# Four feed-forward blocks on one core: the first Silu steps moved ahead of the second batch's rstd, router exponential and routing

## The chip, the cores and the metric

The kernel runs on one NeuronCore of a Trainium2 chip. Times are device microseconds (us) of one execution of the whole program, from launch to end. TensorE (PE) multiplies matrices; ScalarE (ACT) evaluates activation functions, each of which needs its table loaded; VectorE (DVE) and GpSimd (POOL) do elementwise work; SyncE (SP) starts most DMAs. Each engine works through its own queue in order, and semaphores make one wait for another.

## The reference

A network of four layers acts on x, two batches of 512 tokens of 128 features. Each layer adds an attention and then a feed-forward of the normalised x:

```
x = x + xattn_i(layernorm(x), ctx)        # i = 0..3, four kinds of attention
x = x + ffn_i(layernorm(x))

layernorm(x) = (x - mean(x)) / sqrt(var(x) + 1e-5)

ffn_0: gates = softmax(x @ gate_w.T), the best 2 of 8 experts keep theirs, xs = gate * x
       y = sum_e (silu(xs @ w1[e].T + b1[e]) @ w2[e].T + b2[e]) * (xs @ w3[e].T + b3[e])
       + silu(x @ sw1.T) * (x @ sw2.T) @ sw3.T                  # shared part, width 256
ffn_1: gates = softmax, best 4 of 8, renormalised; experts of width 64, shared part of width 256
ffn_2: sigmoid gates, best 1 of 7 (tokens are sorted by expert), shared part of width 352
ffn_3: sigmoid gates, best 2 of 16, renormalised; experts of width 64, shared part of width 128, biases
       each expert: gate * ((silu(x @ w1.T) * (x @ w3.T)) @ w2.T)
```

## The kernel before

Everything lies feature-major in SBUF: 128 features on the partitions, 512 tokens of one batch along the free axis. Five engine programs are written out by hand, one block each (sync, gpsimd, tensor, scalar, vector), with semaphores between them. There is no planner: the order in each queue is the order of the calls in that block.

**Layer norm of a batch c.** TensorE multiplies by a centring matrix (`center`, L581). ScalarE squares and copies the result (`squares`, L1224 and L1225). TensorE takes the mean of the squares (`mean`, L586). ScalarE computes rstd as Exp(-0.5 Ln) (`deviation`, L1230 and L1231). VectorE multiplies (`normalise`, L1549), which gives xn. ScalarE rounds xn to an upper half (`upper_x`, L1294) and VectorE takes the lower half (`lower_x`, L1779), since each large product is made from three matmuls: upper and lower weights times the upper half (L730, L731) and upper weights times the lower half (L734).

**Routing of a batch.** TensorE computes the logits (`logits`, L743). VectorE prepares them (`router_in`, L1707 and L1708, or L1713 and L1715). ScalarE takes the exponential (`router`, L1289). VectorE then does five parts (`router`): probabilities, largest, choose (L1696, L1698), weigh (L1742, or L1753 to L1757) and gate_halves (L1762, L1763). TensorE transposes the gates (`turn_gates`, L754) and VectorE copies them to `gateT` (`turned_gates`, L1774).

**Steps.** A feed-forward goes through steps (tile k, batch c): all tiles of the first batch, then all of the second. Feed-forward 0 has 2 tiles and so 4 steps, feed-forward 1 has 6 tiles and 12 steps, feed-forward 3 has 9 tiles and 18 steps. A step n is: TensorE's gate and up products (`gate_in`, `up_in`), ScalarE's Silu (L1316), VectorE's multiplication (L1827 or L1829), for an expert's tile a broadcast of its gate by TensorE (`gates_out`, L797) and its multiplication by VectorE (L1838), ScalarE's upper half (L1323), VectorE's lower half (L1794, `rest`) and TensorE's `down`. In TensorE's queue `down` of step n-2 stands behind the gate and up products of step n. Products of step n wait for the Silu and the multiplication of step n-2 or n-1, whose PSUM banks they take over.

After the 4 steps of feed-forward 0 come its eight experts (`experts0`), 16 steps with queues of their own: gate broadcast (L962), copy and sign of it (L1376, L1379), products, scaling by VectorE (L1951, L1956), Silu and upper half (L1388, L1390), lower half by GpSimd (L516), output product, two VectorE operations (L1964, L1971) and an addition by GpSimd (L525).

The calls marked `late` take the second batch's layer norm into the feed-forward: it can start only when the attention's last tile is added. Exp and Ln are in one activation table, Silu and Sign in another. ScalarE's `preload_act_table_set` loads a table where it is called; elsewhere a load is placed by the compiler ahead of the first function that needs it, as the Silu table is at L1316 in each of the four feed-forwards.

`keep_busy(n, b)` (L571) makes n products of constants into bank b that nobody reads.

## Time and profile before

| | |
|---|---|
| median of 3 runs | 496.14 us (495.43 to 497.12) |
| the profiled execution | 494.43 us, of which the span from first to last instruction is 492.5 |
| mean granted TensorE clock | 0.974 of full speed |
| busy share of the span | TensorE 90%, VectorE 65%, ScalarE 47%, GpSimd 27% |
| feed-forward 0 with its experts | from about 77 to 156 us of the span |
| feed-forward 1 | from about 193 to 235 us |
| feed-forward 3 | from about 422 to 491 us |

The times of the profile count from the span's start. A group by line gives the count, the busy time, the mean of one and the idle time of the engine just ahead of them, with what ended it. The chain that ended last is followed back from the last instruction, at each step to what released it.

### The profile page before, as it was taken

What the parts mean: (1) busy time and instruction counts of PE and PEld (TensorE: products, weight loads), DVE (VectorE), ACT (ScalarE), POOL (GpSimd) and SP (SyncE); (2) the same over time, 40 slices, a digit from 0 to 9 for tenths busy, and PEclk for the clock granted to TensorE, in tenths of its full rate; (3) what the DMA queues carried; (4) which work ended last, traced back from release to release, by engine and by line L of the source; (5) the groups of instructions that cost most, each with busy time, mean ns of one, the idle gap of its engine ahead of it and who ended that gap; (6) DMA issues with size and microseconds to landing.
All of it is one profiled execution on the core that took longest, in us unless ns stands there. A gap on an engine that the chain in (4) does not pass through costs nothing.

```text
span 492.5 us, 6134 instructions
## 1 busy us (share of the span) xinstructions
PE 442.8 (90%) x1970; PEld 271.9 (55%) x1987; DVE 319.6 (65%) x690; ACT 231.8 (47%) x395; POOL 132.6 (27%) x135
## 2 busy tenths in 40 slices
PE   5788988898998798999998999898869999989996
PEld 2457875555554475665655566687323333456663
DVE  1887725799979775776357375555135576678675
ACT  4044534576763544544511445332037787454442
POOL 0398910067868730007100014143100000000000
PEclk9999999999998999999899989999899999999999
DMA  8812100000000620000000703100100000000000
GB/s 302 337 49 60 54 3 0 1 1 0 1 0 0 236 66 0 1 1 0 1 0 1 317 7 89 34 16 23 44 0 0 0 0 2 0 1 1 0 21 23
DMA packets 10865, 20.84 MB, mean 42 GB/s; under 512 B 1460, under 2 KB 9143, under 8 KB 10306
## 3 DMA queue, kind: packets, MB, share of 16 engines
q1 hardware_dynamic: 10130, 19.38, 11.3%
q0 software_dynamic: 704, 1.06, 0.7%
q8 instruction: 17, 0.28, 0.2%
q14 instruction: 14, 0.11, 0.1%
HBM read 18.86 MB, written 2.91 MB: 44 GB/s over the span
## 4 chain that ended last, share of the span: by engine, by line
PE 62%; DVE 17%; ACT 8%; issue 6%; POOL 4%; DMA 2%; DVEq 0%; SPq 0%; POOLq 0%; PEldq 0%; ACTq 0%
PE ps L730 7%; PE ps L734 6%; PE ps L731 6%; PE ps L661 4%; PE ps L581 3%; PE ps L571 3%; PE ps L1163 3%; PE ps L586 2%; PE ps L1081 2%; PE ps L907 2%; PE ps L928 2%; PE ps L908 2%; POOL xT L525 2%; PE ps L797 2%; PE ps L743 2%
## 5 line engine op out<-in xcount | busy, mean ns | idle before, releaser
L571 PE MATMUL ps<-w_base 128*128 128x512 bf16 x217 | 54.2, 391 | 1.7 <-issue 0.5
L730 PE MATMUL ps<-xnh,wh 128*128 128x512 f32 x112 | 50.1, 447 | 3.4 <-DVE arena L1829 2.1
L734 PE MATMUL ps<-xnl,wh 128*128 128x512 f32 x112 | 44.5, 397 | 0.0
L731 PE MATMUL ps<-xnh,wl 128*128 128x512 f32 x112 | 44.2, 395 | 0.0
L1323 ACT ACTIVATE hidh<-arena 128x512 fp32r<-128x512 f32 x40 | 25.2, 630 | 34.5 <-DVE arena L1838 30.7
L571 PEld LDWEIGHTS ps<-w_base 128*128 128x128 bf16 x234 | 22.5, 101 | 32.7 <-issue 12.8
L516 POOL TENSOR_TENSOR hidl<-arena,hidh 128x512 fp32r<-128x512 f32 x16 | 22.1, 1384 | 48.4 <-ACT hidh L1390 47.7
L661 PE MATMUL ps<-context,arena 128*128 128x144 f32 (+2 forms) x240 | 32.1, 285 | 0.8 <-DVE arena L1587 0.8
L661 PEld LDWEIGHTS ps<-context,arena 128*128 128x128 f32 (+1 forms) x240 | 29.9, 189 | 2.4 <-ACT arena L1251 1.7
L493 POOL TENSOR_TENSOR wl<-stage,wh 128x384 fp32r<-128x384 f32 x28 | 30.4, 1085 | 2.2
L1224 ACT ACTIVATE sq<-ps 128x512 f32<-128x512 f32 x16 | 9.5, 596 | 43.1 <-PE ps L581 43.1
L1794 DVE TENSOR_TENSOR hidl<-arena,hidh 128x512 fp32r<-128x512 f32 x40 | 27.6, 689 | 2.9 <-ACT hidh L1323 1.6
L730 PEld LDWEIGHTS ps<-xnh,wh 128*128 128x128 f32 x112 | 21.2, 189 | 14.8 <-issue 9.6
L730 PE MATMUL ps<-hidh,wh 128*128 128x512 f32 x56 | 25.8, 461 | 3.3 <-DVE arena L1964 1.9
L491 POOL CAST wh<-stage 128x384 fp32r<-128x384 f32 x28 | 14.5, 517 | 52.6 <-PE ps L734 47.4
L1549 DVE TENSOR_TENSOR xn<-xn,rstd 128x512 f32<-128x512 f32 x16 | 11.8, 738 | 25.2 <-ACT rstd L1231 25.2
L581 PE MATMUL ps<-xT,w_base 128*128 128x512 f32 x32 | 21.1, 763 | 7.3 <-DMA w_base<-in_base 5.4
L1838 DVE TENSOR_TENSOR arena<-ps,arena 128x512 f32<-128x512 f32 x24 | 16.5, 689 | 13.4 <-PE ps L797 13.4
L1263 ACT ACTIVATE arena<-arena 128x1232 f32<-128x1232 f32 (+1 forms) x16 | 15.5, 971 | 19.7 <-POOL arena L504 19.6
L734 PE MATMUL ps<-hidl,wh 128*128 128x512 f32 x56 | 23.3, 415 | 1.1 <-POOL hidl L516 0.5
L731 PEld LDWEIGHTS ps<-xnh,wl 128*128 128x128 f32 x112 | 21.3, 190 | 5.1 <-issue 1.7
L734 PEld LDWEIGHTS ps<-xnl,wh 128*128 128x128 f32 x112 | 21.3, 190 | 5.0
(304 smaller groups left out, 969.4 us busy)
## 6 DMA issues: line engine op xcount, KB each, us to landing
stage<-in_units SPq DMA_DIRECT2D x35, 192.0 KB, 4.4
arena<-in_w SPq DMA_DIRECT2D x1, 2464.0 KB, 9.2
w_heads<-in_heads SPq DMA_DIRECT2D x1, 1676.0 KB, 8.5
w_heads<-in_w SPq DMA_DIRECT2D x1, 1344.0 KB, 7.2
w_heads<-in_dft SPq DMA_DIRECT2D x1, 1280.0 KB, 5.9
sorted_x<-in_slots SPq DMA_DIRECT2D x1, 910.0 KB, 10.2
arena<-sorted_x SPq DMA_DIRECT2D x1, 585.0 KB, 4.5
w_a<-in_a SPq DMA_DIRECT2D x1, 580.0 KB, 8.7
```

The source lines that it names most:

```text
L493: nc.gpsimd.tensor_tensor(wl[:, u % RING, :], stage[:, v % STAGED, :], f32(wh[:, u % RING, :]), ALU.subtract).then_inc(unstaged, 1)
L516: nc.gpsimd.tensor_tensor(hidl[:, n % 3, :], hid[:, n % 3, :], f32(hidh[:, n % 3, :]), ALU.subtract).then_inc(X["hl"], 1)
L571: mm(bank(b), idle_rows[:, 0:P], idle_rows[:, 4 * P:8 * P], start=True, stop=True)
L581: mm(bank(ln_bank(i, c)), w("base", "center"), xT[:, c, :], start=True, stop=True).then_inc(ln_xc, 1)
L661: ins = mm(ps[:, 7, SUMS:SUMS + P + heads], probT[0:rows, t % 2, j, :], vblk[0:rows, j, t // TPC, 0:P + heads], start=(j == 0), stop=(j == ...
L730: mm(o, unit_part(wh, u, n), hi, start=start, stop=False)
L731: mm(o, unit_part(wl, u, n), hi, start=False, stop=False)
L734: return mm(o, unit_part(wh, u, n), lo, start=False, stop=stop)
L1263: nc.scalar.activation(score[:, t % 3, 0:heads * S2], score[:, t % 3, 0:heads * S2], ACT.Exp).then_inc(s["prob"], 1)
L1323: nc.scalar.activation(hidh[:, m % 3, :], hid[:, m % 3, :], ACT.Copy).then_inc(s["hh"], 1)
L1794: v_.tensor_tensor(hidl[:, n % 3, :], hid[:, n % 3, :], f32(hidh[:, n % 3, :]), ALU.subtract).then_inc(s["hl"], 1)
L1838: v_.tensor_tensor(hid[:, n % 3, :], bank(4 + g % 2), su[:, n % 2, :], ALU.mult).then_inc(s["h"], 1)
```

## The change

In feed-forwards 0, 1 and 3 the work is reordered:

- **ScalarE.** After the first batch's router exponential the Silu table is loaded by hand and the second batch's squares are taken; then the steps begin. After the upper half of step 0 comes a load of the Exp table, the second batch's Ln and Exp, and a load of the Silu table. The upper half of the second batch's xn follows there in feed-forward 0, one step later in 1 and 3. Its router exponential, again between two loads (`late_router`), comes after step 3's turn in 1 and 3, and in feed-forward 0 within the experts, between the second gate copy and the first hidden Silu.
- **VectorE.** The second batch's normalisation comes after step 1, its `router_in` and `lower_x` ahead of step 2 (feed-forward 0) or 3. The five routing parts go to steps 4, 4, 5, 5, 6 in feed-forward 1 (0 to 4 before), to steps 4, 5, 6, 7, 7 in feed-forward 3 (1 to 5 before), and one step later in the experts. The first batch's transposed gates are copied after step 0's multiplication in 0 and 3, and ahead of it in 1.
- **TensorE.** `up_in` of step 0 comes ahead of the second batch's mean; four fillers follow the mean; the ten fillers of step 2 go; the second batch's logits move from step 1 to ahead of step 2 or 3. The second batch's gate transposes move to step 7 (1) and 8 (3), and one step later in the experts. Ahead of feed-forward 3 fourteen fillers become five.

```diff
+        ROUTED_AT = {1: {4: (0, 1), 5: (2, 3), 6: (4,)}, 3: {4: (0,), 5: (1,), 6: (2,), 7: (3, 4)}}
+        TURNED_AT = {1: 7, 3: 8}
...
 # tensor, ffn
-                    if i in (1, 3) and n == ENDS[i][second][0] - 1:
+                    if n == TURNED_AT.get(i):
                         turn_gates(i, second)
+                    if late and n == (2 if i == 0 else 3):
+                        logits(i, second)
...
-                    if late and n == 2:
-                        keep_busy(10, 5)
                     if n < N:
                         gate_in(n)
+                        up_in(n)
                         if late and n == 0:
                             mean(FFN_LN[i], second)
-                        up_in(n)
+                            keep_busy(4, 5)
                     if n == 1:
-                        if late:
-                            logits(i, second)
...
 # tensor, experts0
-                    if n == 4:
+                    if n == 5:
                         turn_gates(0, 1)
...
 # tensor, slots (ahead of feed-forward 3)
                 center(7, 0)
-                keep_busy(14, 3)
+                keep_busy(5, 3)
                 mean(7, 0)
...
 # scalar
+            def late_router(i, c):
+
+                nc.scalar.preload_act_table_set(EXP_SET)
+                router(i, c)
+                nc.scalar.preload_act_table_set(SILU_SET)
...
                     router(i, first)
-                    if late:
-                        squares(FFN_LN[i], second)
-                        deviation(FFN_LN[i], second)
-                        upper_x(i, second)
-                    router(i, second)
+                    nc.scalar.preload_act_table_set(SILU_SET)
+                    squares(FFN_LN[i], second)
...
+                    if late and n == 1:
+                        nc.scalar.preload_act_table_set(EXP_SET)
+                        deviation(FFN_LN[i], second)
+                        nc.scalar.preload_act_table_set(SILU_SET)
+                    if late and n == (1 if i == 0 else 2):
+                        upper_x(i, second)
+                    if late and i > 0 and n == 3:
+                        late_router(i, second)
...
 # scalar, experts0
+                    if n == 1:
+                        late_router(0, 1)
                     if n >= 1:
                         hidden(n - 1)
...
 # vector, ffn
                     router(i, first)
-                    if late:
-                        normalise(FFN_LN[i], second)
+                    if i == 1:
+                        turned_gates(i, first)
+                for n, (k, c) in enumerate(steps):
+                    if late and n == (2 if i == 0 else 3):
                         router_in(i, second)
                         lower_x(i, second)
-                    turned_gates(i, first)
-                for n, (k, c) in enumerate(steps):
-                    if i in (1, 3):
-                        router(i, second, n - ROUTED_FROM[i])
-                    if i in (1, 3) and n == turns - 1:
+                    for part in ROUTED_AT.get(i, {}).get(n, ()):
+                        router(i, second, part)
+                    if n == TURNED_AT.get(i):
                         turned_gates(i, second)
...
+                    if late and n == 1:
+                        normalise(FFN_LN[i], second)
+                    if n == 0 and i in (0, 3):
+                        turned_gates(i, first)
...
 # vector, experts0
-                    router(0, 1, n)
-                    if n == 5:
+                    if n >= 1:
+                        router(0, 1, n - 1)
+                    if n == 6:
                         turned_gates(0, 1)
```

## Rows read from the trace of the kernel before

**Rows 1.** The page: busy time of each engine; shares of the chain that ended last.

```profile
PE 442.8 (90%) x1970; PEld 271.9 (55%) x1987; DVE 319.6 (65%) x690; ACT 231.8 (47%) x395; POOL 132.6 (27%) x135
...
PE 62%; DVE 17%; ACT 8%; issue 6%; POOL 4%; DMA 2%; DVEq 0%; SPq 0%; POOLq 0%; PEldq 0%; ACTq 0%
```

**Rows 2.** Timeline, ScalarE and VectorE, feed-forward 0: start, us, engine, line [idle before <-releaser].

```profile
78.46 0.60 ACT L1224 ACTIVATE sq<-ps 128x512 f32<-128x512 f32 x1 [1.72 <-PE ps L581]
...
80.76 0.60 ACT L1230 ACTIVATE rstd<-ps 128x512 f32<-128x512 f32 x1 [1.22 <-PE ps L586]
...
82.78 0.63 ACT L1294 ACTIVATE xnh<-xn 128x512 fp32r<-128x512 f32 x1 [0.76 <-DVE xn L1549]
...
84.30 0.68 DVE L1779 TENSOR_TENSOR xnl<-xn,xnh 128x512 fp32r<-128x512 f32 x1
...
84.41 0.23 ACT L1289 ACTIVATE logit<-logit 128x32 f32<-128x32 f32 x1 [1.00 <-DVE logit L1708]
...
84.66 1.28 ACT L1316 ACT_TABLE_LOAD   x1
...
85.95 1.08 ACT L1316 ACTIVATE arena<-ps 128x512 f32<-128x512 f32 x2
```

**Rows 3.** Timeline, TensorE, feed-forward 0.

```profile
84.43 2.11 PE L571 MATMUL ps<-w_base 128*128 128x512 bf16 x9
...
87.42 0.47 PE L730 MATMUL ps<-xnh,wh 128*128 128x512 f32 x1 [0.88 <-DVE arena L1829]
...
87.96 0.39 PE L734 MATMUL ps<-xnl,wh 128*128 128x512 f32 x1
```

**Rows 4.** Groups by line, ScalarE: count, busy us, mean ns, idle before.

```profile
L1316 ACT ACT_TABLE_LOAD x4 | 5.1, 1283 | 0.1
```

**Rows 5.** Timeline, ScalarE, experts of feed-forward 0.

```profile
97.19 0.59 ACT L1379 ACTIVATE arena<-ps 128x512 f32<-128x512 f32 x1
...
97.67 0.72 ACT L1388 ACTIVATE arena<-arena,w_ffn 128x512 f32<-128x512 f32 x1
```

**Rows 6.** Timeline, GpSimd, TensorE and VectorE, experts of feed-forward 0.

```profile
99.13 1.30 POOL L516 TENSOR_TENSOR hidl<-arena,hidh 128x512 fp32r<-128x512 f32 x1 [35.03 <-ACT hidh L1390]
...
100.56 0.42 PE L734 MATMUL ps<-hidl,wh 128*128 128x512 f32 x1
...
106.89 1.27 DVE L1762 CAST gates<-gates 128x32 fp32r<-128x32 f32 x1
```

**Rows 7.** Timeline, TensorE, feed-forward 1.

```profile
202.85 0.47 PE L730 MATMUL ps<-xnh,wh 128*128 128x512 f32 x1 [0.94 <-DVE arena L1829]
...
219.35 0.47 PE L730 MATMUL ps<-xnh,wh 128*128 128x512 f32 x1 [0.30 <-DVE arena L1829]
```

**Rows 8.** Timeline, VectorE, choosing in feed-forward 1: first and last of nine operations.

```profile
204.48 0.08 DVE L1696 MATCH_VALUE_LOAD taken<-top,routed 128x8 f32 x1
...
205.16 0.19 DVE L1698 TENSOR_TENSOR gate_mask<-taken,routed 128x32 f32<-128x32 f32 x1
```

**Rows 9.** Timeline, TensorE and ScalarE, feed-forward 3.

```profile
423.00 3.19 PE L571 MATMUL ps<-w_base 128*128 128x512 bf16 x14
...
423.69 0.59 ACT L1225 ACTIVATE xn<-ps 128x512 f32<-128x512 f32 x1
...
426.02 1.02 PE L586 MATMUL ps<-sq,w_base 128*128 128x512 f32 x2
...
440.34 0.47 PE L730 MATMUL ps<-xnh,wh 128*128 128x512 f32 x1 [1.01 <-DVE arena L1827]
...
457.79 0.48 PE L730 MATMUL ps<-xnh,wh 128*128 128x512 f32 x1
```

**Rows 10.** TensorE's waits (us, times, longest), then stretches of 4 us with granted clock (PEclk).

```profile
PE ps L947 <- DMA arena<-token_y: 1.8, 1, 1.8
...
352.00:356.00 4.00, 3.57 (x11) 1.76 (x12) 1.38 (x2) 0.45 (x1) 0.00 (x0) 0.76 0.07 22
...
356.00:360.00 4.00, 3.58 (x10) 1.11 (x8) 0.00 (x0) 2.10 (x5) 0.00 (x0) 0.81 0.00 0
```

More of the change, by code:

```diff
@@ L373, in program @@
         ENDS = {i: step_ends(i) for i in range(4)}
-        ROUTED_FROM = {1: 0, 2: 3, 3: 1}
+        ROUTED_AT = {1: {4: (0, 1), 5: (2, 3), 6: (4,)}, 3: {4: (0,), 5: (1,), 6: (2,), 7: (3, 4)}}
+        TURNED_AT = {1: 7, 3: 8}
         GROUP = {i: gate_groups(i) for i in range(4)}
@@ L1784, in ffn @@
                 first, second = ORDER[FFN_LN[i]]
-                turns = ENDS[i][second][0]
-                assert i in (0, 2) or turns >= ROUTED_FROM[i] + 5
                 def rest(n):
```

## Prediction

> **What bounds the kernel now.** I read the page first. TensorE is busy for 90% of the span and holds 62% of the chain that ended last, and ScalarE is busy for under half of it [rows 1]. The small waits at the start of the feed-forwards lie on the chain, so I read the timeline of each engine there.
>
> In feed-forward 0 ScalarE takes the second batch's Ln and Exp at 80.76, its upper half at 82.78, the router exponential at 84.41, the Silu table at 84.66, and only then the first two Silus at 85.95 [rows 2], behind everything that concerns the second batch. TensorE meanwhile fills the time with keep-busy products and still waits 0.88 for VectorE's first multiplication, which follows the Silu; step 2 begins at 87.42 and its third product at 87.96 [rows 3]. From there on it runs nearly without a gap. Feed-forward 1 shows the same wait ahead of its step 2 at 202.85 [rows 7]. Feed-forward 3 begins its step 2 at 440.34 [rows 9]. So about 3 us of each start is this wait, and the question is what the second batch's later rstd costs in its place.
>
> **Durations I add with.** A table load takes 1.28 and the next activation starts 0.01 after it [rows 2, 4]. A PSUM read on ScalarE takes 0.60, 0.49 when another follows [rows 2]; a copy to the upper half takes 0.63 [rows 2]. From rstd to the start of the upper half is 0.76, which is VectorE's normalisation [rows 2]. From xn (82.75) to the end of the lower half (84.30 + 0.68 = 84.98) is 2.23, through the logits and the router's first two steps [rows 2]. One 512-column matmul costs 2.11/9 = 0.23, a gate or up product (three of them) 0.70 [rows 3].
>
> **Feed-forward 0, shared tiles: +1.3.** The new first Silu load stands ahead of the second batch's squares, where ScalarE was idle for 1.72 waiting for the centred batch [rows 2]; 1.28 fits into that and costs nothing. TensorE does gate and up of step 0, the mean, four keep-busy products and then step 1; the mean still ends near 80.7, so gate 1 ends at 82.4. Silu 1 ends at 83.05 and the upper half of step 0 at 83.6. Now come load, Ln, Exp: rstd is ready at 83.6 + 1.28 + 0.60 + 0.66 = 86.2, against 82.0 before. xn is there at 86.9. Nothing is left for TensorE in that time, because in its queue the second batch's logits stand ahead of step 2: it idles from 83.6 (after the first batch's gate transposes) to 87.0, and the ten fillers that covered this place are gone. The lower half is ready at 86.9 + 2.23 = 89.1, and the third product of step 2 starts at 89.26 instead of 87.96: +1.3. The second Silu load runs under the normalisation and pushes the upper half to 87.5; that moves only the first two products of step 2 (88.2), not the third. Bounds: +0.9 if step 1 is up to 0.4 earlier than I have it, +1.5 if the fillers cost more. The removed ten fillers cost nothing in themselves, since they stood in the wait before 87.42 [rows 3].
>
> **Feed-forward 0, experts: +3.0.** Here the router exponential with its two loads (1.28 + 0.23 + 1.28 [rows 2], with gaps 2.86) is put between gate copy 1 and the first hidden Silu, where ScalarE had no idle time: the copy starts at 97.19 and the Silu at 97.67 [rows 5]. Behind it wait GpSimd's lower half at 99.13 and the third product of the first expert's output, which started at 100.56, 0.13 after that lower half ended [rows 6]. No cover: TensorE waits 1.8 and then 1.1, in sum 2.9. VectorE waits for the exponential and for gate copy 2, by the same count. Its router steps come one step later, and they are no fewer. The gate cast took 1.27 in this stage [rows 6], against 0.19 for another operation on 32 elements in feed-forward 1 [rows 8], so their new place can give back or cost about 1 on each of two operations. Bounds +0.9 to +4.0; I take the middle, 3.0.
>
> **Feed-forward 1: +1.5.** The start repeats feed-forward 0, 115.4 later (87.42 against 202.85 for step 2 [rows 3, 7]). Here step 2 belongs to the first batch and needs only VectorE's first multiplication. That one is now queued behind the copy of the first batch's transposed gates: the products of step 1 end at 198.5 (82.4 + 0.7 + 115.4), transposes, copy and multiplication add 0.5 to 0.7 each, it ends at 200.3 and step 2 starts at 200.4: a lead of 2.4. Then the lead is lost. The upper half of step 0 ends at 201.0, rstd comes at 203.6 (1.28 + 0.60 + 0.66 later), xn at 204.3, and the logits stand ahead of step 3, so TensorE waits 1.7 at 202.7. ScalarE's second pair of loads (2.86) delays Silu 4 to 211.6. VectorE gets two router parts per step: at step 5 choosing, 204.48 to 205.35 before [rows 8], and weighing with five short operations come to 1.9 ahead of the step's multiplication; the lower half of step 4 is ready at 217.3 and TensorE waits 1.2. The gate halves follow at step 6, ready at 218.2, and the transposes ahead of step 7 wait another 0.5. Step 8, which began at 219.35 [rows 7], begins at 220.8; from there TensorE is the bound as before. Bounds: -2.4 (the lead is kept) to +2.5.
>
> **Feed-forward 3: -1.4.** The fourteen fillers between centre and mean become five. They ran from 423.00 to 426.02, while ScalarE had the squares ready at 423.69 + 0.59 = 424.28 [rows 9]. With five the mean starts at 424.34: -1.68, and all of what follows up to the logits is on the chain. In shifted time the rest goes: the Silu load now stands ahead of the squares (+1.1 on the mean of the second batch), step 2 still starts 3.2 earlier than 440.34 [rows 9], and the lead shrinks through the logits and the loads to 1.5 at step 7. The gates' last two parts fall into one VectorE step, so the transposes ahead of step 8 wait 1.7 and step 8 starts 0.3 later than 457.79 [rows 9]. Sum -1.68 + 0.3 = -1.4; bounds -4.9 (the lead kept) and -0.2.
>
> **Clock: +1.0.** Before, TensorE waited 1.8 for a DMA that brings the sorted tokens back, and the granted clock in the two stretches just behind it, from 352, was 0.76 and 0.81 [rows 10]: part of the time at 1.2 instead of 2.4 GHz, in sum 0.43 x 4 = 1.7 us of full-speed work lost. The 3.4 of idle time in feed-forward 0 has no filler, so I expect one such fall there, of which about 1.0 meets work that is the bound. Bounds: nothing, or 1.7 each in feed-forward 0, the experts and feed-forward 1 (5.1).
>
> **A rule against the change.** The four automatic loads have 0.1 idle ahead of them in sum [rows 4], and the Silu follows at once. The Trainium skill (ScalarE: Activation LUTs, What ACT_TABLE_LOAD costs) counts 1.28 for the load and 1.38 more for a drain, 2.66 for every switch, and advises batching calls by set. By that rule the six new loads on the path (two each in feed-forward 0, the experts and feed-forward 1) would add 6 x 1.38 = 8.3 to my sum; by the rows they add nothing further.
>
> **Sum.** +1.3 + 3.0 + 1.5 - 1.4 + 1.0 = +5.4. The profiled execution took 494.43 (span 492.5 and 1.9 around it), so it would take 499.8; it lies 1.7 below the median of 496.14, to which I add: 501.5.
>
> **Rivals.**
> A, the sum above, its clock share between 0 and 1.7: 500.5 to 502.5, chance 0.60.
> B, faster: the head start is kept. If VectorE's router steps fit into its idle time, feed-forwards 1 and 3 keep 2.4 and 1.7 + 3.2 = 4.9, and the sum is 1.3 + 3.0 + 1.0 - 2.4 - 4.9 = -2.0: 494.1. It decides once 6 of these 7.3 are kept. For it: ScalarE and VectorE have idle time there on average [rows 1]. Against it: the short operations wait for each other, and TensorE's transposes stand in front of the next step. Chance 0.13.
> C, the block in the experts lies in slack: the 2.9 is made up by VectorE later. 5.4 - 2.9 = +2.5: 498.6. For it the cast that was stretched [rows 6]; against it that every engine is held at the same place. Chance 0.12.
> D, three clock falls instead of one: +9.5, 505.6. For it, idle times of 1.5 and 1.7 close together in feed-forward 1. Chance 0.09.
> E, each new load holds ScalarE for as long again as its own 1.28: 6 x 1.28 = 7.7 more, 509.2. Against it the start of the Silu 0.01 after a load [rows 2]. That is the mechanism of the drain in the Trainium skill's page on ScalarE: Activation LUTs. Chance 0.03.
> F, the moves cancel: less of the start is lost and the fillers give back the rest, 496. Chance 0.03.
>
> **The numbers.** A measurement of this kernel can tell about 0.3% (1.5 us) from no change. Slower holds A, D, E and most of C: 0.77. Faster is most of B: 0.11. Same is the rest: 0.12. The range reaches from 496.5, into the low end of C and F, to 505.5, short of D's upper half.
>
> **What would show it.** Step 0's Silu near 79.4 and Ln near 85 in feed-forward 0; TensorE idle ahead of the second batch's logits for over 3; the third product of step 2 near 89.3. In the experts, a first hidden Silu about 3 behind its gate copy, and a wait at the first output product. In feed-forward 1, a wait ahead of the logits and another on the lower half of step 4 or on the transposes. In feed-forward 3 a mean 1.7 earlier after its centre. The prediction is wrong if VectorE's router parts do not delay the lower halves, or if the stage of the experts is no longer than before.

## The result, and the profile after

The changed kernel took 508.14 us (median of 4 runs, 505.17 to 511.31) beside 496.63 for the kernel before on the same chip: ratio 1.0241, 95% interval 1.0161 to 1.0321. Measured a second time it took 509.31 (6 runs) beside 497.02: 1.0276, 1.0208 to 1.0344. It is slower, as forecast, but by 11.5 to 12.3 us and not by 5.4, and above the range of 496.5 to 505.5.

One thing is needed to read the times: executions of one and the same kernel differ with the granted TensorE clock (beside the experiments below the kernel before ran from 490.35 at 0.984 to 502.26 at 0.963), so a ratio leaves out executions more than 1.5% above a kernel's fastest, a median leaves out none, and a stage of a single profile is read together with its time at half clock.

The page of the profiled execution (511.31 us, span 509.5, mean granted clock 0.941 against 0.974 before): busy time of TensorE and shares of the chain, against [rows 1].

```profile
PE 452.0 (89%) x1945; PEld 277.7 (55%) x1960; DVE 318.6 (63%) x690; ACT 246.4 (48%) x407; POOL 132.6 (26%) x135
...
PE 60%; DVE 15%; ACT 10%; issue 6%; POOL 4%; DMA 3%; SPq 0%; DVEq 0%; POOLq 0%; PEldq 0%; ACTq 0%
```

TensorE is busy 9.2 us longer, with 25 recorded products fewer. So the products themselves take longer, which is the first sign of the clock.

Feed-forward 0, timeline of ScalarE and then of TensorE, against [rows 2, 3]. The stage starts 1.72 later in this execution (the two batches' centring products at 79.02 against 77.30), so 1.72 is to be taken off.

```profile
84.05 0.60 ACT L1319 ACTIVATE arena<-ps 128x512 f32<-128x512 f32 x1 [2.28 <-PE ps L735]
...
85.18 1.28 ACT L1328 ACT_TABLE_LOAD   x1
86.47 0.60 ACT L1230 ACTIVATE rstd<-ps 128x512 f32<-128x512 f32 x1
...
87.75 1.28 ACT L1330 ACT_TABLE_LOAD   x1
89.04 0.63 ACT L1300 ACTIVATE xnh<-xn 128x512 fp32r<-128x512 f32 x1
```

```profile
84.54 0.60 PE L755 MATMUL ps<-w_base,gates 128*16 128x128 f32 x4
88.60 1.85 PE L744 MATMUL ps<-w_ffn,xn 128*128 128x8 f32 x8 [3.46 <-DVE xn L1562]
...
91.56 0.80 PE L735 MATMUL ps<-xnl,wh 128*128 128x512 f32 x1
```

Ln begins at 84.75 in the time of before (80.76 there), and TensorE stands idle for 3.46 until the second batch's xn, at 86.88. Then the products themselves are slow: the eight small logits take 1.85 in place of the 1.03 that the same group takes at full clock elsewhere, and the third product of step 2 takes 0.80 against 0.39 in [rows 3]. It begins at 89.84, forecast 89.26.

Table loads, groups by line (count | busy us, mean ns | idle before), against [rows 4]:

```profile
L1310 ACT ACT_TABLE_LOAD x3 | 3.8, 1283 | 0.1
...
L1293 ACT ACT_TABLE_LOAD x3 | 3.8, 1283 | 0.1
```

Experts, timeline of ScalarE and TensorE, against [rows 5, 6]:

```profile
102.14 0.59 ACT L1390 ACTIVATE arena<-ps 128x512 f32<-128x512 f32 x1
102.75 1.28 ACT L1293 ACT_TABLE_LOAD   x1
104.05 0.23 ACT L1289 ACTIVATE logit<-logit 128x32 f32<-128x32 f32 x1
104.29 1.28 ACT L1295 ACT_TABLE_LOAD   x1
105.59 0.72 ACT L1399 ACTIVATE arena<-arena,w_ffn 128x512 f32<-128x512 f32 x1
```

```profile
107.02 0.50 PE L731 MATMUL ps<-hidh,wh 128*128 128x512 f32 x1 [1.80 <-ACT hidh L1401]
...
108.38 0.79 PE L735 MATMUL ps<-hidl,wh 128*128 128x512 f32 x1 [0.63 <-POOL hidl L517]
```

Copy, load, exponential, load and the first hidden Silu stand without a gap, 3.45 from copy to Silu where it was 0.48. TensorE waits 1.80 and 0.63.

Feed-forward 1, TensorE, against [rows 7]; here 11.26 is to be taken off (centre at 203.93 against 192.67):

```profile
211.61 0.47 PE L731 MATMUL ps<-xnh,wh 128*128 128x512 f32 x1 [1.46 <-DVE arena L1840]
...
215.63 1.03 PE L744 MATMUL ps<-w_ffn,xn 128*128 128x8 f32 x8 [1.70 <-DVE xn L1562]
...
231.52 0.49 PE L735 MATMUL ps<-hidl,wh 128*128 128x512 f32 x1 [0.83 <-DVE hidl L1805]
232.44 0.60 PE L755 MATMUL ps<-w_base,gates 128*16 128x128 f32 x4 [0.42 <-DVE gates L1776]
...
235.43 0.47 PE L731 MATMUL ps<-xnh,wh 128*128 128x512 f32 x1 [0.30 <-DVE arena L1840]
```

Feed-forward 3, TensorE, against [rows 9]; 16.61 is to be taken off (438.65 against 422.04):

```profile
440.95 1.12 PE L587 MATMUL ps<-sq,w_base 128*128 128x512 f32 x2
...
472.87 0.87 PE L755 MATMUL ps<-w_base,gates 128*32 128x128 f32 x4 [1.66 <-DVE gates L1776]
```

Last, stretches of 4 us with each engine's busy time and instructions, the granted clock (third figure from the end), DMA share and GB/s. In the kernel before no half microsecond of feed-forwards 0, 1 and 3 and of the experts was below full clock; its falls lay in other stages, as in [rows 10]. After:

```profile
88.00:92.00 4.00, 3.34 (x11) 2.65 (x12) 1.44 (x4) 1.66 (x2) 0.00 (x0) 0.50 0.00 0
108.00:112.00 4.00, 3.62 (x7) 2.36 (x8) 3.44 (x14) 3.22 (x6) 1.60 (x2) 0.50 0.00 0
216.00:220.00 4.00, 4.00 (x14) 2.63 (x15) 1.52 (x3) 2.28 (x5) 0.00 (x0) 0.64 0.02 4
220.00:224.00 4.00, 4.00 (x10) 2.65 (x9) 2.54 (x6) 3.45 (x5) 0.00 (x0) 0.51 0.00 0
472.00:476.00 4.00, 3.13 (x10) 2.23 (x10) 1.97 (x6) 0.69 (x1) 0.00 (x0) 0.64 0.00 0
```

0.50 is 1.2 GHz, half of full speed. Each of the four stages has such a stretch, which begins within one of the new waits or right behind it, and most of it falls on time in which TensorE is busy (3.13 to 4.00 of each 4 us).

Stage by stage, one profiled execution each: length in us and, in brackets, time at half clock. The marks are the second batch's centring product of feed-forwards 0 and 1, the first gate broadcast of the experts, the first 77-column product of attentions 1 and 2, and the first centring product of feed-forward 3; the last stage ends with TensorE's last product. Layer 2 here is attention 2, feed-forward 2 and attention 3. The kernels of the other rows come below.

| | up to ffn 0 | ffn 0 | experts | attention 1 | ffn 1 | layer 2 | ffn 3 |
|---|---|---|---|---|---|---|---|
| before | 77.30 (3.4) | 16.88 (0) | 58.56 (0) | 39.93 (3.4) | 42.27 (0) | 187.10 (17.1) | 67.15 (0) |
| after | 79.02 (3.4) | 20.10 (6.8) | 62.95 (6.8) | 41.86 (10.2) | 47.03 (6.8) | 187.69 (20.5) | 67.52 (3.4) |
| after, again | 77.09 (0) | 20.11 (6.8) | 63.00 (6.8) | 41.86 (10.2) | 47.02 (6.8) | 187.30 (20.5) | 67.52 (3.4) |
| holes filled | 77.21 (0) | 19.67 (3.4) | 62.53 (0) | 42.38 (10.2) | 44.41 (0) | 187.58 (20.5) | 66.34 (1.1) |
| fillers taken from before | 77.08 (0) | 19.42 (6.8) | 58.54 (0) | 42.93 (13.7) | 43.83 (3.4) | 181.22 (6.8) | 68.43 (3.4) |
| five fillers ahead of ffn 3 | 77.25 (3.4) | 16.90 (0) | 58.53 (0) | 40.76 (3.4) | 42.30 (0) | 189.73 (23.9) | 65.86 (0.8) |
| block at the end | 78.85 (3.4) | 20.07 (6.8) | 59.99 (0) | 40.75 (3.4) | 48.09 (10.2) | 182.95 (10.2) | 67.42 (3.4) |
| block at the end, old routing, filled | 77.21 (0) | 18.07 (0) | 59.02 (0) | 42.87 (13.7) | 44.23 (0) | 181.32 (6.8) | 66.34 (1.0) |
| only 1 and 3 | 77.85 (0) | 16.88 (0) | 58.57 (0) | 40.80 (3.4) | 44.24 (0) | 181.37 (6.8) | 67.54 (3.4) |
| only 1 and 3, again | 77.40 (3.4) | 16.90 (0) | 58.54 (0) | 41.10 (3.4) | 47.03 (6.8) | 187.52 (20.5) | 67.55 (3.4) |
| only 0 | 77.03 (0) | 20.07 (6.8) | 62.96 (6.8) | 41.90 (10.2) | 42.48 (0) | 181.22 (6.8) | 67.17 (0) |
| shift by 11 | 77.01 (0) | 19.38 (3.4) | 62.99 (6.8) | 43.46 (6.8) | 44.02 (0) | 188.52 (20.5) | 67.57 (3.4) |
| shift by 18 | 77.08 (0) | 20.40 (6.8) | 64.62 (10.2) | 45.84 (13.7) | 44.00 (0) | 181.12 (6.8) | 67.47 (3.4) |
| rstd early in 1 and 3 | 77.25 (0) | 16.91 (0) | 58.58 (0) | 41.19 (6.8) | 40.59 (0) | 184.62 (13.7) | 64.01 (0) |
| rstd early in 0, 1 and 3 | 77.07 (3.4) | 15.02 (0) | 58.97 (0) | 43.55 (13.7) | 40.50 (0) | 182.86 (10.2) | 63.97 (0) |

### The profile page after: what moved, and what is told of

Read it like the earlier page. It is cut to its first block, busy times and chain, and to the rows that moved or that the text cites. A ratio compares the mean times of both kernels' runs of the same rounds, so it can differ in the third digit from the quotient of the medians.

```text
span 509.5 us, 6096 instructions
## 1 busy us (share of the span) xinstructions
PE 452.0 (89%) x1945; PEld 277.7 (55%) x1960; DVE 318.6 (63%) x690; ACT 246.4 (48%) x407; POOL 132.6 (26%) x135
## 3 DMA queue, kind: packets, MB, share of 16 engines
q1 hardware_dynamic: 10130, 19.38, 11.1%
## 4 chain that ended last, share of the span: by engine, by line
PE 60%; DVE 15%; ACT 10%; issue 6%; POOL 4%; DMA 3%; SPq 0%; DVEq 0%; POOLq 0%; PEldq 0%; ACTq 0%
PE ps L731 6%; PE ps L735 6%; PE ps L732 5%; PE ps L662 4%; PE ps L572 3%; PE ps L1163 3%; PE ps L587 3%; PE ps L582 2%; PE ps L1081 2%; PE ps L907 2%; PE ps L928 2%; DMA w_heads<-in_heads 2%; PE ps L908 2%; POOL xT L526 2%; PE ps L744 2%
## 5 line engine op out<-in xcount | busy, mean ns | idle before, releaser
L731 PE MATMUL ps<-xnh,wh 128*128 128x512 f32 x112 | 51.4, 459 | 2.1 <-DVE arena L1840 1.8
L572 PE MATMUL ps<-w_base 128*128 128x512 bf16 x192 | 46.5, 379 | 1.4 <-PE ps L735 0.4
L735 PE MATMUL ps<-xnl,wh 128*128 128x512 f32 x112 | 46.5, 415 | 0.1
L732 PE MATMUL ps<-xnh,wl 128*128 128x512 f32 x112 | 45.9, 410 | 0.0
L572 PEld LDWEIGHTS ps<-w_base 128*128 128x128 bf16 x207 | 19.3, 98 | 28.6 <-issue 11.0
L582 PE MATMUL ps<-xT,w_base 128*128 128x512 f32 x32 | 20.0, 723 | 7.2 <-DMA w_base<-in_base 5.2
L732 PEld LDWEIGHTS ps<-xnh,wl 128*128 128x128 f32 x112 | 22.4, 200 | 4.6 <-issue 1.0
```

What stands on the lines that cost most here:

```text
L572: mm(bank(b), idle_rows[:, 0:P], idle_rows[:, 4 * P:8 * P], start=True, stop=True)
L582: mm(bank(ln_bank(i, c)), w("base", "center"), xT[:, c, :], start=True, stop=True).then_inc(ln_xc, 1)
L731: mm(o, unit_part(wh, u, n), hi, start=start, stop=False)
L732: mm(o, unit_part(wl, u, n), hi, start=False, stop=False)
L735: return mm(o, unit_part(wh, u, n), lo, start=False, stop=stop)
```

## Experiments

### The clock, from both sides

Theory T1 of the first runs: the waits are as forecast, and the excess is the clock behind them. Rival T2: the order itself costs more. Later expectations use the same letters for their own two theories and say which.

**The holes filled.** The changed kernel with constant products in the waits:

```diff
                     if late and n == (2 if i == 0 else 3):
+                        keep_busy({0: 14, 1: 7, 3: 1}[i], 5)
                         logits(i, second)
+                    if i == 1 and n == 2:
+                        keep_busy(5, 5)
...
+                    if i == 3 and n == 8:
+                        keep_busy(7, 7)
...
 # experts0, ahead of the first output product
+                    if n == 0:
+                        pe.wait_ge(X["shared"], B)
+                        keep_busy(7, 7)
```

> The changed kernel with constant products (fillers) put into the places where TensorE stood idle: 14 ahead of the second batch's logits in feed-forward 0, 7 ahead of the first expert's output product, 5 ahead of step 2 and 7 ahead of the logits in feed-forward 1, 1 ahead of the logits and 7 ahead of the second batch's gate transposes in feed-forward 3. No other order changes, and no wait gets shorter. Theory 1 (the clock): the waits themselves cost the +4.4 of the sum without its clock term, and what is beyond that (some 7) is TensorE at 1.2 GHz behind the unfilled holes; so about 501 to 503, with the mean granted clock back near 0.97. Theory 2 (the order): the loads on ScalarE and the routing on VectorE hold TensorE more than was counted; fillers change nothing: 508, plus or minus 1.5.

Measured 504.66 (4 runs): ratio to the kernel before 1.014 (1.0070 to 1.0209). By T2 the fillers would have changed nothing; 3.5 us came back. T1's 501 to 503 is missed too: the clock of this execution is 0.962 and not 0.97, for attention 1 and layer 2 still hold 10.2 and 20.5 at half clock, and the experts alone keep an excess of 4.0. In the table the half-clock time goes to 3.4, 0, 0 and 1.1 in the four changed stages, the 1.1 at the very end of TensorE's work. Feed-forward 1 gives back 2.6 and feed-forward 3 1.2. The experts give back only 0.4: their excess is not the clock.

**The fillers taken away and nothing else.** The kernel before without its ten constant products in step 2:

```diff
-                    if late and n == 2:
-                        keep_busy(10, 5)
```

> The kernel before, with only the ten fillers of step 2 taken out of feed-forwards 0, 1 and 3. They stand in a wait, so no instruction waits longer for another. Theory 1 (the clock): TensorE is idle for about 3 us in three places and falls to 1.2 GHz behind them: 1.5 to 3 each, 500 to 505. Theory 2 (the order): no change, 496 plus or minus 1.5.

Measured 496.73 beside 497.28, ratio 1.0049 (0.9998 to 1.0099; 10 runs). On the whole time that is no clear difference: T1's 500 to 505 is missed, and T2's 496 holds for the sum. In the stages T2 does not hold: feed-forward 0 is 2.5 longer, feed-forward 1 1.6 and feed-forward 3 1.3, and attention 1 3.0, but layer 2 had 6.8 at half clock in this execution and was 5.9 shorter than in the profile of before. Feed-forward 0 in this kernel, stretches and TensorE's timeline:

```profile
84.00:88.00 4.00, 0.96 (x4) 0.73 (x3) 2.77 (x6) 3.23 (x5) 0.00 (x0) 0.72 0.00 0
88.00:92.00 4.00, 4.00 (x10) 3.07 (x10) 1.85 (x3) 1.11 (x2) 0.00 (x0) 0.50 0.00 0
```

```profile
87.20 0.77 PE L730 MATMUL ps<-xnh,wh 128*128 128x512 f32 x1 [3.04 <-DVE arena L1827]
```

Step 2 starts at 87.20, after a wait of 3.04 in place of 0.88 [rows 3], and 10.12 after the start of the stage, as before. So the fillers bought no time at this place, but a full clock behind it: the other profiles that keep them in feed-forward 0 (five fillers, only 1 and 3 twice, rstd early in 1 and 3) show no half clock there either. That they shorten the whole program is not shown.

**Five fillers ahead of feed-forward 3**, alone, in the kernel before:

```diff
-                keep_busy(14, 3)
+                keep_busy(5, 3)
```

> The kernel before, with only the fourteen fillers ahead of feed-forward 3 cut to five. By the sum: the mean starts 1.68 earlier, 494.5 to 495. If the fillers are needed for the clock there: 496 to 498.

Measured 496.59 (10 runs), ratio 0.9965 (0.9926 to 1.0005), on the whole time no clear difference. The stage fell by 1.29, about three quarters of the recorded 1.68, with 0.8 at half clock at the very end; unlike the ten, these fillers leave no long fall in the stage when they go.

### The experts: what in them costs 4.0

**The block moved** out of the experts to the end of feed-forward 0 on ScalarE:

```diff
 # scalar, ffn, after the last step
+                if i == 0:
+                    late_router(0, second)
...
 # scalar, experts0
-                    if n == 1:
-                        late_router(0, 1)
```

> The changed kernel, with the router exponential of feed-forward 0 and its two loads moved from between gate copy 1 and the first hidden Silu of the experts to the end of the shared steps, where ScalarE was idle for 2.1 us ahead of the first gate copy. Theory 1: the block cost 2.9 and a clock fall behind it of about 1.5; here at most 0.8 of it is left, so 504 to 505.5. Theory 2 (order, no clock): 2.9 less 0.8, 506. Rival C of the prediction (the block lay in slack): 508, no change.

Measured 501.42 (10 runs), ratio 1.0059 (1.0011 to 1.0107), below all three forecasts. Part of that is less half-clock time in attention 1 and layer 2 (table), so the stage decides. The experts take 59.99, without half clock, 2.5 less than with the holes filled, so the block did lie on the path and rival C, slack, falls.

**And the routing back at its old steps**, with the fillers of feed-forwards 0, 1 and 3 kept:

```diff
 # vector, experts0
-                    if n >= 1:
-                        router(0, 1, n - 1)
-                    if n == 6:
+                    router(0, 1, n)
+                    if n == 5:
                         turned_gates(0, 1)
...
 # tensor, experts0
-                    if n == 5:
+                    if n == 4:
                         turn_gates(0, 1)
```

> The changed kernel with the second batch's router exponential and its loads at the end of feed-forward 0, the experts' routing steps and gate transposes where they were before, and fillers in the waits of feed-forwards 0, 1 and 3. If the 1.4 that the experts still cost with the block moved (59.99 against 58.56) come from the routing one step later, they fall to 58.6 to 59.0. If they come from the loads ahead of the first gate copies (copy 1.6 later), they stay at 59.5 to 60.5 or more. Time: 496 to 500, by 1.5 to 4 below the kernel with the fillers alone (504.7).

Measured 496.14 beside 499.04 (10 runs), ratio 0.9950 (0.9909 to 0.9990). The experts fall to 59.02: the routing one step later had cost 1.0. The last 0.5 is put down to the two loads ahead of the gate copies, since TensorE's second gate broadcast now waits 0.36 for ScalarE's copy and did not wait before. Feed-forward 0 is 18.07 without any half clock, 1.2 above before. Its stretches, and the wait for xn that was 3.46:

```profile
84.00:88.00 4.00, 3.42 (x20) 1.92 (x18) 2.08 (x5) 3.79 (x5) 0.00 (x0) 1.00 0.00 0
88.00:92.00 4.00, 3.74 (x15) 2.78 (x16) 2.13 (x5) 1.59 (x3) 0.00 (x0) 1.00 0.00 0
```

```profile
86.79 1.03 PE L744 MATMUL ps<-w_ffn,xn 128*128 128x8 f32 x8 [0.44 <-DVE xn L1567]
```

### The halves, and why they do not add up

**Only feed-forwards 1 and 3 changed**, each edit of the steps made conditional, and the experts as before:

```diff
-                    if late and n == (2 if i == 0 else 3):
+                    if late and i > 0 and n == 3:
                         logits(i, second)
...
-                    if late and n == 1:
+                    if late and i > 0 and n == 1:
                         nc.scalar.preload_act_table_set(EXP_SET)
                         deviation(FFN_LN[i], second)
...
 # experts0
-                    if n == 1:
-                        late_router(0, 1)
```

> Feed-forwards 1 and 3 changed as in the changed kernel; feed-forward 0 and the experts as before. By the recorded terms: +1.5 - 1.4 = +0.1, about 497.4 beside 497.3. Theory T1 (the terms of the order are right, the clock term is too small): feed-forward 1 shows one half-clock stretch of 3.4 or 6.8 us behind its waits and is 2 to 5 longer than its 42.27, feed-forward 3 is 67.15 plus 0 to 0.5, feed-forward 0 and the experts stay at 16.9 and 58.6; sum +2 to +5, time 499.5 to 502.5. Theory T2 (all the excess comes out of feed-forward 0 and its experts): feed-forward 1 at most 1.5 longer, no half-clock stretch in it, time 496 to 498.

Measured 498.33 beside 499.04 (12 runs), ratio 0.9938 (0.9889 to 0.9986). T1's 499.5 to 502.5 is missed and T2 is nearer. Feed-forward 1 was 2.0 longer, with no half-clock stretch behind the same wait. The same kernel a second time:

> Feed-forwards 1 and 3 changed, feed-forward 0 and the experts as before, once more, unaltered: its first profile showed no half-clock stretch in feed-forward 1, where the changed kernel shows 6.8 us with the same instructions. If the fall there needs an earlier fall ahead of it, feed-forward 1 is 44.2 again with none; if it is chance, it may be 46 to 48 with 3.4 to 10.2 us.

501.19 in this one execution, feed-forward 1 at 47.03. The two profiles of one kernel, the logits' wait and a stretch behind it, first and second:

```profile
205.81 1.03 PE L744 MATMUL ps<-w_ffn,xn 128*128 128x8 f32 x8 [1.73 <-DVE xn L1574]
```

```profile
208.00:212.00 4.00, 4.00 (x16) 2.51 (x15) 3.28 (x8) 2.74 (x5) 0.00 (x0) 1.00 0.00 0
```

```profile
205.65 1.03 PE L744 MATMUL ps<-w_ffn,xn 128*128 128x8 f32 x8 [1.70 <-DVE xn L1574]
```

```profile
208.00:212.00 4.00, 4.00 (x10) 2.44 (x9) 2.18 (x7) 1.78 (x3) 0.00 (x0) 0.50 0.00 0
```

The waits agree within 0.03 us. The clock behind them does not: 1.00 once and 0.50 once. That is worth 2.8 in the stage, and layer 2, whose instructions nobody touched, is 6.2 longer in the second.

**Only feed-forward 0 and its experts changed**, feed-forwards 1 and 3 as before, with their fillers:

```diff
 # from the kernel before
+                    if i == 0 and n == 2:
+                        logits(i, second)
-                    if late and n == 2:
+                    if late and i > 0 and n == 2:
                         keep_busy(10, 5)
...
+                    if i == 0 and n == 1:
+                        nc.scalar.preload_act_table_set(EXP_SET)
+                        deviation(FFN_LN[i], second)
+                        nc.scalar.preload_act_table_set(SILU_SET)
+                        upper_x(i, second)
...
 # experts0
+                    if n == 1:
+                        late_router(0, 1)
```

> Feed-forward 0 and the experts changed as in the changed kernel; feed-forwards 1 and 3 as before, with their fillers. By the recorded terms +1.3 + 3.0 and one clock fall of 1.0: +5.3. Theory T2 (the excess comes out of feed-forward 0 and its experts and what their clock falls bring): feed-forward 0 about 20.1, experts about 63, with about 7 us at half clock in each, and more half-clock time behind them in attention 1 or later than the 3 to 7 of the kernels that leave feed-forward 0 as it was; +7.5 to +11 on the median. Theory T1 (each place adds its own falls, independent of the others): +6 to +7.5, the half-clock time of attention 1 and layer 2 no longer than in the kernel before.

Measured 502.78 beside 497.02 (12 runs), +5.8; the ratio of 1.0082 (1.0031 to 1.0133) is that of six executions, 497.5 to 500.2 with a granted clock of 0.961 to 0.968, and the other six took 505.3 to 509.2 with 0.944 to 0.951. The median lies just below T1 (+6 to +7.5) and further from T2. The profile, from the first six, has feed-forward 0 and the experts as T2 put them (20.07 and 62.96), and T2's longer half-clock time in attention 1 (10.2), but not in layer 2 (6.8).

**The changed kernel once more:**

> The changed kernel once more, unaltered, to see which of its half-clock stretches are there in every execution. If the waits themselves bring them, feed-forward 0, the experts and feed-forward 1 show about 6.8 us at half clock each again, and the median is 507 to 509. If they are chance, at least one of the three shows none, and the median is nearer to 503.

All of it came again: 6.8, 6.8, 10.2, 6.8 and 20.5 at half clock, stages equal within 0.4 but for the first.

On the medians the halves are +5.8 and -0.7, together +5.1, but the whole is +11.5 to +12.3. Each of the ten executions of the changed kernel had a granted clock of 0.938 to 0.956, while each half had some above and some below (0.944 to 0.968, 0.953 to 0.984).

**The start of feed-forward 1 shifted** in the changed kernel, with nothing inside it altered, by 11 and in a second kernel by 18 products of 0.23, of which 0.85 us fall into a wait, so that it starts about 1.7 and 3.3 later. The rival of the theory W below is that the clock behind the same waits depends on the moment at which they come:

```diff
+            keep_busy(11, 5)
             ffn(1, late=True)
```

> The changed kernel with 11 constant products ahead of feed-forward 1 (11 x 0.23 = 2.5 us of TensorE, 0.85 of them in its wait there, so the feed-forward starts about 1.7 later); all that happens inside it stays. Theory W (the waits of feed-forward 1 bring its half-clock stretch wherever they stand): 6.8 us at half clock and 47.0 again, the half-clock time of layer 2 about 20, median 1.7 above the changed kernel, 509 to 511. [...]

> [...] Theory W: 6.8 us at half clock and 47.0, median 3.3 above the changed kernel, 511 to 513. [...]

Measured 509.04 beside 497.66 with 11 (ratio 1.0172, 1.0106 to 1.0238) and 507.40 with 18 (1.0210, 1.0162 to 1.0258). The wait for xn ahead of the logits is there again, and the clock behind it is full, here with 11:

```profile
214.32 1.03 PE L744 MATMUL ps<-w_ffn,xn 128*128 128x8 f32 x8 [1.72 <-DVE xn L1563]
```

```profile
216.00:220.00 4.00, 4.00 (x16) 2.45 (x14) 3.26 (x8) 2.76 (x4) 0.00 (x0) 1.00 0.00 0
```

Theory W, that the waits alone bring the fall, is out: feed-forward 1 takes 44.0 in both. The rival fits, but no rule for the moment came of it: feed-forward 0, ahead of the shift, differed in these executions too (3.4 in one). The median did not fall by those 3 us, for the products themselves take time and other stages held other falls.

### A version faster than both

What the changed kernel moves too late is the rstd: TensorE's queue stands behind the logits. **The second batch's rstd and normalisation stay first, and its upper half, lower half and router exponential move** behind the first steps, the exponential to step 2, with its routing one part per step but for two parts in one step of feed-forward 1. The gate transposes come at steps 7 and 8, as in the changed kernel. In feed-forwards 1 and 3:

```diff
 # from the kernel before; scalar, ffn
                         squares(FFN_LN[i], second)
                         deviation(FFN_LN[i], second)
+                    if i == 0:
                         upper_x(i, second)
-                    router(i, second)
+                        router(i, second)
+                    nc.scalar.preload_act_table_set(SILU_SET)
...
+                    if late and i > 0 and n == 1:
+                        upper_x(i, second)
+                    if late and i > 0 and n == 2:
+                        late_router(i, second)
...
+        ROUTED_AT = {1: {3: (0, 1), 4: (2,), 5: (3,), 6: (4,)}, 3: {3: (0,), 4: (1,), 5: (2,), 6: (3,), 7: (4,)}}
```

with four fillers for the ten and five ahead of feed-forward 3.

> The second batch's rstd stays ahead of the first Silu in feed-forwards 1 and 3 and only the router exponential moves to step 2, with one routing part per VectorE step where there is room; the ten fillers of step 2 become four there; feed-forward 0 and experts as before; five fillers ahead of feed-forward 3. If what costs in the changed kernel is the late rstd (logits behind a 1.7 wait) and the crowded routing (T1), both starts keep a part of the lead: feed-forward 1 shorter than 42.27 by 0.5 to 2.5, feed-forward 3 shorter than 65.9 by 0 to 2, time 491 to 496. If the pair of loads around the router exponential alone eats the lead (T2), feed-forward 1 stays at 42.3 or more and the time is that of the five fillers alone, 496 to 498.

Measured 487.71 beside 499.04 (6 runs): ratio 0.9772 (0.9722 to 0.9821). Feed-forward 1 takes 40.59 and feed-forward 3 64.01, both without half clock. TensorE does not wait for the logits any more:

```profile
199.53 1.03 PE L744 MATMUL ps<-w_ffn,xn 128*128 128x8 f32 x8
...
215.97 0.60 PE L755 MATMUL ps<-w_base,gates 128*16 128x128 f32 x4 [0.41 <-DVE gates L1776]
```

**The same in feed-forward 0**, with two fillers, and the router exponential after the last shared tile:

```diff
 # from the kernel above
-                    if i == 0:
-                        upper_x(i, second)
-                        router(i, second)
                     nc.scalar.preload_act_table_set(SILU_SET)
...
-                    if late and i > 0 and n == 1:
+                    if late and n == (0 if i == 0 else 1):
                         upper_x(i, second)
...
+                if i == 0:
+                    late_router(0, second)
```

> As the kernel with early Silu steps in 1 and 3, and in feed-forward 0 too, with two fillers there and the router exponential of the second batch after the last shared tile. T1: feed-forward 0 is shorter by up to 1.5, the experts longer by 1.4 as in the kernel that moved the block (59.99 against 58.56), so within 1 of the kernel that leaves feed-forward 0 as it was: 491 to 497. T2 (experts pay for every delay of the router exponential): 2 to 4 above it.

Measured 486.27 (6 runs): 0.9751 (0.9708 to 0.9794), the lowest median here ("rstd early in 0, 1 and 3" in the table), though its interval overlaps with that of the kernel above. Feed-forward 0 wins 1.9, the experts lose 0.4. So the late rstd with its own pair of loads and the crowded routing were what ate the lead (T1 of both expectations), and not the pair of loads around the router exponential, which is still there. How much each of them had, the two kernels do not tell, as they change them together. Feed-forward 0 gains a little more than the 1.5 allowed for, the experts lose less than the 1.4, and both times lie below T1's ranges. The four changed stages sum to -6.4 in the profiles, the medians to -12.8. The two profiled executions are only 6.5 apart: that of before lay 4.6 below the 499.04 measured beside the new kernel, and that of the new kernel 1.6 above its own. The clock of the six executions is 0.971 to 0.985, that of the kernel before measured beside it 0.957 to 0.977. At 0.984 and 0.985 the new kernel took 484.9 to 485.4 (three executions) and the kernel before, beside other experiments, 490.4 to 490.6 (three): 5 to 6 at the same clock. The rest of the 12.8 goes with fewer falls, in stages that were not followed.

## Why the prediction was wrong, step by step

**Feed-forward 0, +1.3: right.** The xn wait was forecast to end at 87.0 and ended at 86.88 (88.60 less 1.72). Without half clock the stage is 1.2 longer (18.07 against 16.88).

**"The removed ten fillers cost nothing in themselves": wrong.** They cost no time where they stood. Taken out alone they made the three feed-forwards 2.5, 1.6 and 1.3 longer in the profile, with 6.8, 3.4 and 3.4 at half clock behind the empty places.

**Experts, +3.0: right in kind, 1.0 too small.** 62.53 without half clock is +4.0. The block gives 2.5 of it. The routing one step later gives 1.0, and I had priced it at nothing ("they are no fewer"). The loads keep 0.5 even ahead of the copies. Of my two waits, 1.8 and 1.1, the first is there (1.80) and the second is 0.63.

**Feed-forward 1, +1.5: 2.0.** Step 2 at 200.35 (forecast 200.4), logits' wait 1.70 (1.7), lower-half wait 0.83 (1.2), transposes' wait 0.42 (0.5). Step 8 comes 3.4 after the forecast 220.8; in the profile without half clock only 0.6 after it (222.80 less 1.43). So the lead is lost as forecast, and rival B falls: it needed 6 of 7.3 kept.

**Feed-forward 3, -1.4: -0.8.** The mean starts at 424.34, as forecast, and the transposes wait 1.66 (1.7). Without the fall behind that wait the stage is 66.34.

**Clock, +1.0: the step that failed.** I took one fall, in feed-forward 0, of the size of [rows 10], and counted 1.0 of it. There are four places with 6.8, 6.8, 6.8 and 3.4, in sum 23.8 us at half clock. Against the same stages without or nearly without it they cost 2.0, 0.4, 2.8 and 1.2, in sum 6.4. Attention 1, untouched, adds 1.9 with 10.2 for 3.4; it has 13.7 in the fastest kernel too, so this part may not belong to the change. The mistake was twofold: I took the size from a single DMA wait of 1.8, and I asked only how long a filler's place was, not what the clock does after it. Rival D had the right kind with three falls of 1.7 each, and I gave it 0.09; its 505.6 still lies below the 508.14 measured.

The sum for the second profile of the changed kernel: order 1.2 + 4.0 + 2.0 - 0.8 = 6.4 (4.4 forecast), clock 6.4 in the four stages and 1.9 in attention 1 (1.0 forecast). That is 14.7, as the profile has it (the end at 503.90 against 489.19). The profiled execution of before lay 2.6 below the 497.02 measured beside it, and 12.1 remain of the 12.3 measured. The granted clock gives a second view of the split: nine executions of the kernel before with 0.956 to 0.958 took 499.0 to 502.0, and the two of the changed kernel with 0.955 and 0.956 took 507.8 and 505.2, in the mean 6.5 more at the same clock, about the 6.4 of the order.

**The loads.** Rival E is out. All of the new loads took 1283 ns, began 0.02 after the activation ahead of them, and the next activation that waited for nothing else began 0.01 later, as in the experts above (102.14 to 105.59). The Trainium skill (ScalarE: Activation LUTs, What ACT_TABLE_LOAD costs) counts a drain of 1.38 with each switch; here nothing of it is seen.

What stays open: why the changed kernel falls into the long pattern in every execution and its halves only in some. The shifts show that the place in time has a part in it, not which. Nor is each fall tied to a long wait: with the block at the end and with both shifts the fall of feed-forward 3 came 18 us after the stage's start, with no wait of TensorE above 0.4 in the 8 us ahead of it, and none came behind the 1.66.

## What to carry to other kernels

Fillers that seem to stand in a wait anyway may be paying for the clock behind it: before taking them out, price the stage behind the place at half clock. Price a fall at half its length, times the share of it in which TensorE is the bound: each us at half clock cost 0.4 to 0.5 us in feed-forward 1 and layer 2, 0.3 in feed-forward 0, and under 0.1 in the experts, where VectorE was busy for 18.53 and 19.75 of the 20 us from 97 and from 117 in the kernel before. And when a late step is to be moved out of the way, look at which queue stands behind its result: here the router exponential could wait, the rstd could not.

## What the runs showed of the hardware

- Nearly all stretches at half clock in the stages of the table lasted 3.4, 6.8, 10.2 or 13.7 us, and waits of 1.46 and 1.70, 4 us apart, were followed by 6.8 of them in three profiled executions, by 10.2 in one and by none in three.
- The price can be read where only the clock differs: layer 2, the same instructions, took 181.12 with 6.8 at half clock and 189.73 with 23.9 (in the kernel with five fillers): 0.50 us for each us. Feed-forward 1 took 44.24 without and 47.03 with 6.8: 0.41.
- The spread of the kernel before, 490.35 to 502.26 in the 76 executions beside the experiments, goes with the granted clock, 0.985 to 0.956: the three at 0.984 and 0.985 took 490.4 to 490.6, the nine at 0.956 to 0.958 took 499.0 to 502.0.
